# Two dense blocks and one gathered block per group in a graph attention layer, for three and one

**Profile.** How to read it: one execution, slowest core, us unless ns; L and a number is a source line. 1 busy time by engine, 2 the same in 40 slices (tenths; PEclk the granted TensorE clock), 3 DMA queues, 4 the chain that set the end, 5 groups by cost and what they waited for, 6 DMA issues and landing times. The chain is left out here.

```text
span 1874.3 us, 30929 instructions
## 1 busy us (share of the span) xinstructions
PE 1654.3 (88%) x11427; PEld 1126.8 (60%) x11427; DVE 1159.1 (62%) x2275; ACT 909.8 (49%) x1787; POOL 381.1 (20%) x334
## 2 busy tenths in 40 slices
PE   5499999999997999999899999954489989999995
PEld 4387777777774444444444444433477777777773
DVE  7899999999994110101223333338478887777775
ACT  3377777777774000000211111116388877777674
POOL 6222200000000000000000000000465554445550
PEclk9699999999998999999899999977789999999997
DMA  4166556556556888885688988718556665556541
GB/s 131 58 234 247 220 223 244 219 223 243 226 216 234 293 268 259 257 254 181 236 286 275 284 274 264 226 48 277 172 179 193 195 189 169 170 184 188 173 145 41
DMA packets 192866, 393.58 MB, mean 210 GB/s; under 512 B 11578, under 2 KB 171784, under 8 KB 186081
## 3 DMA queue, kind: packets, MB, share of 16 engines
q1 hardware_dynamic: 140612, 306.33, 48.0%
q0 software_dynamic: 19424, 66.16, 11.7%
q10 hardware_dynamic: 32700, 19.37, 3.4%
HBM read 296.88 MB, written 94.92 MB: 209 GB/s over the span
## 5 line engine op out<-in xcount | busy, mean ns | idle before, releaser
L1189 PE MATMUL wide<-l_piece,l_x_hi 128*128 128x512 f16 (+1 forms) x1274 | 462.4, 370 | 7.6 <-DMA l_piece<-counts 7.6
L1191 PE MATMUL wide<-l_piece,l_x_lo 128*128 128x512 f16 (+1 forms) x1274 | 461.9, 370 | 0.0
L1841 PE MATMUL wide<-att_wh,shared 128*128 128x258 f16 x1274 | 350.5, 287 | 99.1 <-DVE shared L1719 94.3
L1841 PE MATMUL bank<-att_wh,shared 128*128 128x258 f16 x2352 | 417.6, 283 | 0.0
L1640 POOL DMA_INDIRECT acc<-weighted_rows,edge_pairs x168 | 199.2, 1186 | 957.1 <-DMA weighted_rows<-att_wh 780.1
L793 ACT CAST count_stage<-wide 128x784 f16<-128x784 f32 x392 | 318.1, 813 | 141.0 <-PE wide L744 139.2
L1898 ACT ACTIVATE att_steps<-feat,att_steep_src 128x384 bf16<-128x384 f32 (+1 forms) x637 | 324.0, 590 | 119.8 <-DVE shared L1719 115.8
L758 PE MATMUL bank<-zs,count_stage 128*128 128x256 f16 x2401 | 333.8, 273 | 0.0
L1841 PEld LDWEIGHTS bank<-att_wh,shared 128*128 128x128 f16 x2352 | 238.2, 101 | 37.8
L758 PEld LDWEIGHTS bank<-zs,count_stage 128*128 128x128 f16 x2401 | 230.8, 97 | 26.1
L744 PE MATMUL wide<-shared 128*128 128x196 f16 x1568 | 206.8, 254 | 31.7 <-DVE shared L670 23.6
(11 more groups left out here) (250 smaller groups left out, 1509.7 us busy)
## 6 DMA issues: line engine op xcount, KB each, us to landing
l_piece<-counts SPq DMA_DIRECT2D x168, 896.0 KB, 4.9
counts<-count_stage SPq DMA_DIRECT2D x49, 1568.0 KB, 7.0
shared<-counts SPq DMA_DIRECT2D x84, 672.0 KB, 4.3
weighted_rows<-att_wh SPq DMA_DIRECT2D x7, 906.5 KB, 5.8
table_h<-l_hrow ACTq DMA_DIRECT2D x12, 264.0 KB, 3.5
l_piece<-counts SPq DMA_DIRECT2D x14, 224.0 KB, 2.5
feat<-a_dst_line SPq DMA_DIRECT2D x1, 3136.0 KB, 11.3
shared<-in_x ACTq DMA_DIRECT2D x12, 256.0 KB, 4.7
```

The source lines that it names most:

```text
L1189: nc.tensor.matmul(bank[v][:, 0:n * P], x_hi[:, blk_h, :], moving, start=(blk_h == 0), stop=False)
L1191: mm = nc.tensor.matmul(bank[v][:, 0:n * P], x_lo[:, blk_h, :], moving, start=False, stop=(blk_h == NB - 1))
L1841: mm = nc.tensor.matmul(bank[2 * (d + 1) + kind][:, 0:2 * HE], masks[:, s % 2, kind, d, h, :], wh[:, b, kind * 2 * HE:(kind + 1) * 2 * HE] ...
```

**Starting point.**

| what | value |
|---|---|
| median of 3 runs | 1870.23 us (1869.83 to 1873.13) |
| the profiled execution's own time | 1876.09 us |
| its span | 1874.3 us |
| mean granted clock of TensorE over the span | 0.942 |
| TensorE matmul busy | 1654.3 us (88%) |
| VectorE busy | 1159.1 us (62%) |
| ScalarE busy | 909.8 us (49%) |
| GpSimd busy | 381.1 us (20%) |
| `L1841`, dense matmuls of the attention | 3626, 768.1 us busy |
| `L1898`, steps of the attention | 637, 324.0 us busy |

**Reference program.**

```python
def _L1_gnn_ref(x, edge_index, W, att_src, att_dst, bias):
    h = x @ W
    a_src = h @ att_src
    a_dst = h @ att_dst
    src = jnp.concatenate([edge_index[0], loop])
    dst = jnp.concatenate([edge_index[1], loop])
    e = jax.nn.leaky_relu(a_src[src] + a_dst[dst], 0.2)
    e_max = jax.ops.segment_max(e, dst, num_segments=n)
    e_exp = jnp.exp(e - e_max[dst])
    denom = jax.ops.segment_sum(e_exp, dst, num_segments=n)
    alpha = e_exp / denom[dst]
    out = jax.ops.segment_sum(alpha[:, None] * h[src], dst, num_segments=n)
    return out + bias
...
x = _layernorm(x + _L1_gnn_ref(x, edge_index, W, att_src, att_dst, bias), axis=-1)
```

**Modification.** Groups of four blocks (three dense and one gathered) become groups of three (two dense and one gathered): 16 blocks are gathered in place of 12, and there are 17 groups in place of 13. Steps and masks have three buffers in place of two. The gathered block's work is cut into five parts of four tiles, placed one by one behind units 4 to 8 (on TensorE 5 to 9). The evictions of the second banks by VectorE move from behind unit 0 to behind unit 1. Four chunks of rows are weighted ahead of the first unit, and the broadcast row is loaded in two transfers.

```diff
+ND = 2
+GQ = ND + 1
...
-    NJ = (NB - 1) // 4
+    NJ = (NB - 1) // GQ
...
-            ND = 3
+            NV = 3
+            EP = 4
+            NEP = -(-(GT + 1) // EP)
...
-            steps = ring("steps", [P, 2, ND, MB, P], mybir.dt.bfloat16)
+            steps = ring("steps", [P, NV, ND, MB, P], mybir.dt.bfloat16)
...
# SyncE, stores of the table and reads of counts
-                    for c in range(PC):
+                    def keep(c):
...
+                    for c in range(AHEAD):
+                        keep(c)
+                    for c in range(AHEAD, PC):
+                        read(NS + c - AHEAD)
+                        keep(c)
...
# VectorE, dense masks
-                        if s >= 2:
-                            dve.wait_ge(mask_used, s - 1)
+                        if s >= NV:
+                            dve.wait_ge(mask_used, s - NV + 1)
...
# VectorE, gathered masks, one part of EP tiles
-                    def edge_split(j):
-                        dve.wait_ge(edge_hot, j + 1)
-                        dve.wait_ge(edge_stepped, j + 1)
-                        nc.vector.tensor_tensor(edge_pos, edge_rest, edge_step, ALU.min).then_inc(edge_pos_ready, 1)
-                        dve.wait_ge(edge_pos_ready, j + 1)
-                        nc.vector.tensor_tensor(edge_rest, edge_rest, edge_pos, ALU.subtract).then_inc(edge_rest_ready, 1)
+                    def edge_split(j, i):
+                        n = j * NEP + i
...
+                        two = slice(i * EP // 2, (i + 1) * EP // 2)
...
+                        dve.wait_ge(edge_hot, n + 1)
+                        dve.wait_ge(edge_stepped, n + 1)
+                        nc.vector.tensor_tensor(edge_pos[:, two], edge_rest[:, two], edge_step[:, two], ALU.min).then_inc(edge_pos_ready, 1)
...
# VectorE, order of the work
+                    for c in range(AHEAD):
+                        weigh_on(c)
...
                     for q in range(NQA):
                         for c in range(PC):
...
-                            split(q, c, 0)
-                            if c == 0 and q:
-                                take_second(q - 1)
-                            split(q, c, 1)
+                            for k in range(NU):
+                                split(q, c, k)
+                                m = c * NU + k
+                                if q and m == 1:
+                                    take_second(q - 1)
+                                if q and 4 <= m < 4 + NEP:
+                                    edge_split(q - 1, m - 4)
                             if q:
                                 finish(q - 1, c)
-                                if c == 1:
-                                    edge_onehot(q - 1)
-                                if c == 3:
-                                    edge_split(q - 1)
+                            elif c + AHEAD < PC:
+                                weigh_on(c + AHEAD)
...
# TensorE
-                        pe.wait_ge(edge_got[j % 2], 16 * GT * (j // 2 + 1))
+                        pe.wait_ge(edge_got[i][j % 2], 16 * min(EP, GT - i * EP) * (j // 2 + 1))
...
+                        for m in range(NM):
+                            unit_sums(q, m // NU, m % NU)
+                            if q and 5 <= m < 5 + NEP:
+                                edge_sums(q - 1, m - 5)
...
# ScalarE
-                            if q and 2 <= m < 7:
-                                edge_steps(q - 1, 4 * (m - 2), 4 * (m - 1))
-                            if q and m == 11:
+                            if q and 4 <= m < 4 + NEP:
+                                edge_steps(q - 1, m - 4)
+                            if q and m == 12:
                                 root(q - 1)
                                 load(q)
```

More of the change, by code:

```diff
@@ L534, in _ @@
                     link(nc.vector.tensor_scalar(fast[:], mx[0:1, 0:1], 0.5, None, ALU.is_lt))
-                    nc.vector.tensor_scalar(gidx[:], bank[3][:, P + 3:P + 4 * NJ:4], lane[:, 0:1], None, ALU.add)
+                    nc.vector.tensor_scalar(gidx[:], bank[3][:, P + GQ - 1:P + GQ * NJ:GQ], lane[:, 0:1], None, ALU.add)
                 @block.tensor
@@ L1457, in build @@
                                                           sm("line_stored"))
-            row_in = sm("row_in")
+            row_in, rest_in = sm("row_in"), sm("row_rest_in")
             line_dram = nc.dram_tensor("a_dst_line", [NB, P], F32).ap()
@@ L1467, in _ @@
                 sp.wait_ge(line_out, 16)
-                sp.dma_start(row[:], line_dram.rearrange("(a b) p -> a (b p)", a=1).partition_broadcast(P)).then_inc(row_in, 16)
+                line_all = line_dram.rearrange("(a b) p -> a (b p)", a=1)
+                for part in (slice(0, ND * P), slice(ND * P, NP)):
+                    sp.dma_start(row[:, part], line_all[:, part].partition_broadcast(P)).then_inc(row_in if part.start == 0 else rest_in, 16)
             @block.scalar
@@ L1533, in build @@
             at = n_piece
-            masks = room16[:, at:at + n_mask].rearrange("p (v k s b n) -> p v k s b n", v=2, k=2, s=ND, b=MB)
+            masks = room16[:, at:at + n_mask].rearrange("p (v k s b n) -> p v k s b n", v=NV, k=2, s=ND, b=MB)
             at += n_mask
+            tmp = shared[:, at // 2:at // 2 + 2 * PH * D].rearrange("p (v b f) -> p v b f", v=2, b=PH)
             edge_rest = room16[:, at:at + n_hot].rearrange("p (t n k) -> p t n k", n=P, k=2)
@@ L1541, in build @@
             n_more = (2 * P * NCC - at) // WR
-            NRT = n_acc + n_more
-            assert NRT >= GT and 2 * at + 4 * 2 * PH * D <= 4 * P * NCC
+            NRT = min(n_acc + n_more, 2 * GT)
+            assert GT <= NRT <= 2 * GT and EP * NEP == EDGE_TILES and 2 * 2 * PH * D <= 2 * n_hot
             acc16 = acc[:].bitcast(F16)
-            tmp = shared[:, at // 2:at // 2 + 2 * PH * D].rearrange("p (v b f) -> p v b f", v=2, b=PH)
             def edge_row(i):
@@ L1588, in build @@
             got = [sm(f"piece_got{c}") for c in range(NS)]
-            edge_got = [sm(f"edge_rows_got{c}") for c in range(2)]
+            edge_got = [[sm(f"edge_rows_got{c}_{v}") for v in range(2)] for c in range(NEP)]
             block = c3.enter_context(nc.Block())
             FL = 7
+            AHEAD = 4
             def dense(q):
-                return min(ND, NB - 4 * q)
+                return min(ND, NB - GQ * q)
             def slots(q):
@@ L1603, in span @@
                 a, z = slots(q)
-                return slice((4 * q - 1 + a) * P, (4 * q - 1 + z) * P)
+                return slice((GQ * q - 1 + a) * P, (GQ * q - 1 + z) * P)
             def nodes_of(dram, q):
@@ L1616, in read @@
                         sp.dma_start(piece[:, g % NS, 0:dense(q), :], counts.rearrange("s l n -> l s n")[
-                            :, 4 * q:4 * q + dense(q), c * PH * P:(c + 1) * PH * P]).then_inc(got[g % NS], 16)
+                            :, GQ * q:GQ * q + dense(q), c * PH * P:(c + 1) * PH * P]).then_inc(got[g % NS], 16)
                     for g in range(NS):
                         read(g)
-                    for c in range(PC):
+                    def keep(c):
                         sp.wait_ge(low_ready, 2 * c + 2)
@@ L1624, in _ @@
                                      wh_bits[:, c * PH:(c + 1) * PH, :]).then_inc(table_out, 16)
-                        read(NS + c)
-                    for g in range(NS + PC, NQA * PC):
+                    for c in range(AHEAD):
[3 more added lines that the diff above has]
+                        keep(c)
+                    for g in range(NS + PC - AHEAD, NQA * PC):
                         read(g)
@@ L1638, in _ @@
                             if i >= NRT:
-                                pool.wait_ge(edges_used, (i - NRT) // GT + 1)
+                                pool.wait_ge(edges_used, (i - NRT) // GT * NEP + (i - NRT) % GT // EP + 1)
                             pool.indirect_dma_start(edge_row(i).bitcast(I32), None, wtab,
                                                     bass.IndirectOffsetOnAxis(ap=gpairs[:, j, t, 0:1].bitcast(U32), axis=0)
-                                                    ).then_inc(edge_got[j % 2], 16)
+                                                    ).then_inc(edge_got[t // EP][j % 2], 16)
                 with pool.Else():
@@ L1699, in add_own @@
                         for d in range(dense(q)):
-                            b = 4 * q + d
+                            b = GQ * q + d
                             if b // PH == c:
@@ L1720, in split @@
+                        nc.vector.tensor_tensor(pos, p_in, steps[:, s % NV, 0:n, 0:hn, :].rearrange("p s b n -> p s (b n)"), ALU.min
                                                 ).then_inc(pos_ready, 1)
                         dve.wait_ge(pos_ready, s + 1)
-                        nc.vector.tensor_tensor(masks[:, s % 2, 1, 0:n, 0:hn, :].rearrange("p s b n -> p s (b n)"), p_in, pos,
```

(88 more changed lines are left out.)

16 lines of the change are left out of this document (5 added, 11 removed).

**Estimate beforehand.** TensorE's 37.4 us of matmuls in a 44.36 us group, with the hand-over, set the pace. Savings of 16 us (groups), 15 (gather gap) and about 5 (first group) make 36, from 1870.2 to 1834 us, range 1812 to 1862.

**Outcome.** Change in run time: -4.1%.

The changed kernel takes 1795.52 us (median of 4 runs, 1793.17 to 1796.34) for 1871.68 us of the kernel before in the same set of runs. The ratio is 0.9585, with a 95% interval of 0.956 to 0.9611: 4.1% less time, twice what was forecast, and outside the range.

What follows compares the result with a forecast made beforehand.

Steps and rivals of the forecast that it cites:

- TensorE bounds the kernel before, with 37.4 us of matmuls in a group: Attention stage, full group of 44.36 us: 334 matmuls need 37.4 us and set the pace, together with the hand-over between groups.
- Afterwards VectorE needs about 29 us for a group and ScalarE about 29.5, and the limit moves to them: Changed full group: TensorE needs 26.5 us, VectorE about 29, ScalarE about 29.5, so the limit leaves TensorE.
- A group takes 31.5 us: Changed full group: 31.5 us, as a third mask buffer and two early splits should hide most of the hand-over.
- 11 x 44.4 = 488 becomes 472, 16 us less: Full groups of the attention stage: 11 of 44.4 us become 15 of 31.5 us, saving 16 us.
- Four gathers suffice to begin, and the gap before group 1 gives back 15 us: Gap at 1340 to 1350 during the first 19 gathers: earlier table and four gathers recover 15 of about 20 us.
- The first group saves about 5 us and the tail stays: Ends of the attention stage: first group loses one dense block's splits, about 5 us, and pays a later start; tail unchanged.
- The way to the other side, 34.5 us a group from waits in turn and 1880 us: Attention groups: three level engines wait in turn, as short units allow; 518 for 488, less 20, 1880 us; chance slower 0.08.

Runs made afterwards that it cites:

- the first experiments: Follow-up kernels, each timed with the kernel before in its own set of runs; the first listed, old mix with all the rest new, took 1779.71 us.

**Why the forecast fell short.**

The cause of the measured outcome first. The gain came from the new order and buffers with which the gathered block is served, and not from gathering more blocks. With the mix of before (three dense blocks and one gathered) and all the rest of the change, the kernel took 1779.7 us, 16 less than the changed kernel; with the new mix alone it took 1914.5 us, 42 more than before. And with the gathered work in one part of 20 tiles for five of four, nothing else, the changed kernel took 1876.9 us: all of the gain was gone. The parts are not the whole of it: at the mix of before the new kernel with one part took 1815.0 us, so there the parts are worth 35 us, and the third buffer, the places of the work and the rows weighted ahead are together worth another 55. The kernel before let TensorE stand 3.0 to 3.6 us in each group for want of a mask, and in seven of the ten groups behind the first full one the granted clock then fell. In five of them that cost 2.6 to 2.9 us more, 28 matmuls at half the clock in one looked at closely. The changed kernel never lets TensorE stand for over 0.9 us in a steady group, and its granted clock is 1.00 from 1440 to 1740 us.

Point by point:

- **TensorE bounds the kernel before, with 37.4 us of matmuls in a group.** Right: 334 matmuls at 0.1116 us are 37.3. But the rest of the 44 us was put down to the hand-over of the banks between groups, because VectorE waited 4.4 us for TensorE, and the lower clock was left out: the one stretch read for the matmuls was one with the clock at 1.00. That wait was not at the hand-over. It stood before unit 12 (of 0 to 13), whose masks need the buffer of unit 10, and TensorE was late with that one because it had just worked through the 40 gathered matmuls, which the kernel before gives it in one lump (1598.7 to 1603.2 us in the trace). The hand-over itself cost TensorE 0.3 us (before the matmul at 1612.91 us). Reading which unit the wait stood before would have told.
- **Afterwards VectorE needs about 29 us for a group and ScalarE about 29.5, and the limit moves to them.** The place is right, VectorE works without a break in a steady group. By size VectorE needs 28.5, and ScalarE's busy time is 285.0 of 300 us, 27.1 in a group.
- **A group takes 31.5 us.** This is the step that failed. It measured 28.5: ScalarE needs 27.1 us and not 29.5, and the 2 us added for three level engines waiting on each other never came, since with short parts three buffers are enough to cover every exchange. That is 15 x 3.0 = 45 us. With the gathered work in one part a group takes 33.0 us, with two buffers 30.5.
- **11 x 44.4 = 488 becomes 472, 16 us less.** The 44.4 was one group, one whose clock had fallen; the mean of the ten groups behind the first full one was 43.3, so the left side was 476, and the right side, at 28.4 in the mean, was 426: 50 us less for the 16. The left side was 12 us too high and the right side 46, so the error of the one hid a part of the error of the other.
- **Four gathers suffice to begin, and the gap before group 1 gives back 15 us.** Right in size: the first full group takes 66.7 us before and 35.0 after, 23.4 and 6.6 over the mean of the others, so 17 less. It took both parts of the change: with one chunk weighted ahead for four the kernel took 10.7 us more, and with the gathered work in one part this group took 49.7 us.
- **The first group saves about 5 us and the tail stays.** The start of the stage saved 6.6. The tail became shorter by 7.2 us, which had not been counted: it was 42.1 us long before and is 34.9 now; with the gathered work in one part it is 40.2, so most of it is the parts again.
- **The way to the other side, 34.5 us a group from waits in turn and 1880 us.** One part gives nearly this time, 33.0 us a group and 1876.9 us, and there TensorE and VectorE do wait for each other in turn, 4.1 us and then 3.0 to 4.9. But it is not what had been named: the waits come from the long piece and not from short units, the lower clock is a part of them, and 14.7 us of the time lie in the gap of the first full group, which takes 49.7 us for 35.0. That the two times agree is in part luck. The forecast named the parts for the start only.

Breaking the lump cost VectorE more operations, 15 of 512 elements (about 6.4 us) for three of 2560 (4.4), and the changed kernel was still 81 us faster with it. The Trainium skill, Perfetto Trace Analysis, section Optimizing Scalar/DVE Operations, says this of such a case: "If Scalar/Vector aren't saturated, but are causing bubbles on other engines, breaking up instructions may allow work to be completed sooner." The traces agree: with the lump VectorE was busy for 238.8 of 300 us and TensorE waited 37.2 us for its masks; with the cut the two are 289.1 and 12.3 us.

What stays open: at the old mix the lump costs 1.3 us a group once three buffers and the new order are there, while a group of the kernel before takes 6 us more than TensorE's matmuls. Which of the buffer, the place of the second evictions and the places of the gathered work makes that difference wasn't separated. At the new mix the third buffer alone is worth 26 us. Why the clock fell behind some of the stands and not behind others is open too.

**What to carry to other kernels.**

Where several engines hand small pieces round through few buffers, look for the one long piece of work that all of them must pass: it costs its own time on each engine in turn, and if it lets TensorE stand, it can cost a lower clock behind it as well. Cut it to the size of the buffered units before changing the balance of work between engines, and try the schedule at the old balance too; here that was the better kernel. Before a wait is named after a cause, look which piece of work the waiting instruction stands before.

**What the runs showed of the hardware.**

In one group of the kernel before TensorE's granted clock fell from 1.00 to 0.50 after a stand of 3.0 us, and matmuls of 258 columns started every 0.215 us for 0.111. The same stand isn't always followed by it: in ten groups with stands of 3.0 to 3.6 us the clock stayed at 1.00 in three, one of them with 3.55 us. With the new mix alone there is a stand of 3.2 to 3.6 us in each of the 14 groups behind the first, and nine of them stayed at 1.00. With the changed kernel's gathered work in one part the stands were 3.9 to 4.5 us, and all 14 groups show 0.90 or 0.95. The times of the kernel before go with it: its 13 runs beside the first experiments lie between 1863.7 us at a mean clock of 0.952 and 1883.5 at 0.938, while the four of the changed kernel lie within 3.2 us. In kernels whose waits stayed at 1.2 us or less the steady state showed 1.00. The Trainium skill, TensorE: Matmul & The Clock Gate, Part 1, describes two levels, 1.2 GHz when idle and 2.4 GHz when busy; the rows show both, as 0.50 and 1.00. What I had not expected is the size in a kernel whose TensorE is busy for 272 of 300 us: in five of ten groups the slow matmuls cost about as much as the wait before them.
